# Two projection phases in front of attention: another order of the norm, the products and the small matmuls, with two product banks

**Trace summary.** One profiled execution on the slowest core, in us unless ns is written; L12 is line 12 of the kernel. 1 busy time (PEld: TensorE's weight loads), 2 busy tenths in 40 slices (PEclk: granted clock), 3 DMA queues, 4 the chain that ended last, 5 costly groups with the idle time before them and its releaser, 6 DMA issues. The chain is left out here.

```text
span 2708.0 us, 43742 instructions
## 1 busy us (share of the span) xinstructions
PE 2310.3 (85%) x16000; PEld 1491.2 (55%) x16000; DVE 1663.4 (61%) x2622; ACT 1205.3 (45%) x1731; POOL 865.4 (32%) x1226
## 2 busy tenths in 40 slices
PE   6758888888887799998995997878996999999952
PEld 4421221222121477775563765566775999999951
DVE  2768999999996533333763664553333666666634
ACT  1325888888887043442332333034542333333310
POOL 0441111111110022221443111006703666666556
PEclk9777999999999899999875999889997999999985
DMA  4452222222221200000233443430202222222124
GB/s 162 146 178 83 72 68 66 72 68 68 70 68 55 78 1 0 0 0 23 92 104 109 134 133 113 146 118 10 101 14 92 76 77 76 77 76 76 40 64 150
DMA packets 164917, 213.66 MB, mean 79 GB/s; under 512 B 24784, under 2 KB 123760, under 8 KB 161648
## 3 DMA queue, kind: packets, MB, share of 16 engines
q1 hardware_dynamic: 158576, 194.21, 22.1%
q0 software_dynamic: 6144, 16.79, 2.0%
HBM read 110.14 MB, written 99.61 MB: 77 GB/s over the span
## 5 line engine op out<-in xcount | busy, mean ns | idle before, releaser
L993 DVE TENSOR_REDUCE att_top<-att_ps_m 128x1 f32<-128x512 f32 x1024 | 635.6, 684 | 30.6 <-PE att_ps_m L903 29.5
L979 ACT ACTIVATE att_prob<-att_ps_s 128x1024 f32<-128x1024 f32 x512 | 502.9, 1024 | 94.1 <-PE att_ps_s L921 94.1
L903 PE MATMUL att_ps_m<-att_kx,att_qx 56*128 56x512 bf16 x1024 | 331.3, 393 | 87.4 <-DVE att_top L993 73.6
L921 PE MATMUL att_ps_s<-att_qx,att_kx 59*128 59x512 bf16 x1024 | 319.4, 387 | 2.1 <-ACT att_prob L979 1.8
L903 PEld LDWEIGHTS att_ps_m<-att_kx,att_qx 56*128 56x128 bf16 x1024 | 81.4, 93 | 421.8 <-DVE att_top L993 349.7
L2157 POOL TENSOR_TENSOR exp_hid_low<-exp_hid,exp_hid_high 128x256 fp32r<-128x256 f32 x320 | 245.5, 791 | 208.4 <-DVE exp_hid_high L2190 208.4
L933 PE MATMUL att_ps_o<-att_prob,att_v 128*32 128x512 f32 x2048 | 273.6, 606 | 0.8 <-ACT att_prob L979 0.5
L2190 DVE CAST exp_hid_high<-exp_hid 128x256 fp32r<-128x256 f32 x320 | 132.1, 424 | 135.5 <-ACT exp_hid L2120 133.8
L124 PE MATMUL exp_ps_h<-exp_x_low,exp_w_high 128*128 128x256 f32 x640 | 193.7, 303 | 2.8 <-POOL exp_w_low L2146 2.8
L2120 ACT ACTIVATE exp_hid<-exp_ps_h,exp_b 128x256 f32<-128x256 f32 x320 | 152.2, 476 | 87.7 <-PE exp_ps_h L126 80.2
L837 POOL TENSOR_TENSOR att_neg<-att_zero,att_top 128x16 f32<-128x16 f32 x64 | 14.2, 221 | 543.4 <-DVE att_top L993 543.4
(11 more groups left out here) (282 smaller groups left out, 5282.9 us busy)
## 6 DMA issues: line engine op xcount, KB each, us to landing
o_rows<-att_o SPq DMA_DIRECT2D x96, 256.0 KB, 2.2
exp_w<-in_exp_w SPq DMA_DIRECT2D x16, 1024.0 KB
att_qx<-q_parts SPq DMA_DIRECT2D x128, 112.0 KB
q_parts<-prj_parts SPq DMA_DIRECT2D x16, 768.0 KB, 3.6
att_qx<-q_parts SPq DMA_DIRECT2D x32, 384.0 KB
expert_rows<-row_zero SPq DMA_DIRECT2D x42, 256.0 KB, 3.0
exp_rows<-expert_rows SPq DMA_DIRECT2D x42, 256.0 KB
expert_out<-exp_y SPq DMA_DIRECT2D x40, 256.0 KB
```

The costliest lines, as they stand in the source:

```text
L903: pe.matmul(bank(step)[:, :], qx[u][lo:lo + DOT, jj, q * P:(q + 1) * P], kx[u][lo:lo + DOT, :], start=True, stop=True).then_inc(s_unit, 1)
L921: mm = pe.matmul(ps_s[half][:, j % HALF, :], kx[u][lo:lo + FULL, kt * P:(kt + 1) * P], qx[u][lo:lo + FULL, j // TILES, :], start=True, sto ...
L979: act.activation(prob[:, kt % 2, HALF * half:HALF * (half + 1), :], ps_s[half][:, :, :], ACT.Exp, scale=SCALE).then_inc(s_prob, 1)
L993: dve.tensor_reduce(top[n % 2][:, col:col + 1], bank(("top", UNITS * n + m))[:, :], AX.X, ALU.max).then_inc(s_top, 1)
```

**Timings so far.**

- median of 3 runs: 2709.3 us
- profiled execution, its own time: 2709.85 us
- its span in the profile: 2708.0 us
- granted TensorE clock, mean over the span: 0.921
- busy over the span: PE, DVE, ACT, POOL: 2310.3 us (85%), 1663.4 us (61%), 1205.3 us (45%), 865.4 us (32%)
- projection of layer 0, 60 to 180 us: PE, DVE busy, clock: 94.18 of 120 us, 95.74 of 120 us, 0.82
- projection of layer 1, 1320 to 1340 us: PE, DVE busy, clock: 18.61 of 20 us, 14.41 of 20 us, 0.83
- turn of tile 0 begins, layer 1, two batches running: 1332.72 us and 1353.48 us

**Reference program.**

```python
h = _layernorm(x) * (1 + scale) + shift          # modulation per batch
# layer 0: 32 heads of 8, 8 key heads
Q = (h @ Wq.T).reshape(b, s, H, D)
K = (h @ Wk.T).reshape(b, s, KVH, D)
V = (h @ Wv.T).reshape(b, s, KVH, D)
Q = x * cos + _rotate_half(x) * sin              # of Q, and the same of K
# layer 1: 16 heads of 16, 4 key heads, the same projections and rotation, then
q = q / jnp.linalg.norm(q, axis=-1, keepdims=True).clip(1e-12) * qk_temp[None]
k = k / jnp.linalg.norm(k, axis=-1, keepdims=True).clip(1e-12)
```

**Modification.** The norm's centred and squared values get two buffers and the mean a bank of its own; to make room there are two product banks for three. Centring batch b+2 moves from the end of VectorE's turn of batch b to right behind the turn of tile 0. A product is issued as its two halves (one per 128 input channels), with small matmuls between the halves: a part of the variance, the head sums, the turned V, a part of the spread. The head sums of tile 2 of one batch move into the first product of the next. ScalarE's order follows.

```diff
         wait(act, self.s_var, b - self.deep + 1)
         act.activation(self.sq[w][:, :, :], self.xc[w][:, :, :], ACT.Square).then_inc(self.s_squared, 1)
 
-    def pe_var(self, pe, b):
-        pe.wait_ge(self.s_squared, b + 1)
-        wait(pe, self.s_std, b)
-        for q in range(QT):
+    def pe_var(self, pe, b, tiles=range(QT)):
+        if 0 in tiles:
+            pe.wait_ge(self.s_squared, b + 1)
+            wait(pe, self.s_std, b)
+        for q in tiles:
             for c in range(DT):
                 mm = pe.matmul(self.ps_var[:, q:q + 1], self.sq[b % self.deep][:, c, q * P:(q + 1) * P], self.k.mean_of[:, 0:1],
                                start=(c == 0), stop=(c == DT - 1))
-        mm.then_inc(self.s_var, 1)
+        if QT - 1 in tiles:
...
         parts = [sb(pre + f"parts{t}", [P, PARTS, S], BF16) for t in range(ROT)]
         vT = sb(pre + "vT", [P, S])
         vpad = sb(pre + "vpad", [P, L.G, QT, VW])
-        ps_x = [ps(pre + f"ps_x{t}", [P, S]) for t in range(ROT)]
+        ps_x = [ps(pre + f"ps_x{w}", [P, S]) for w in range(2)]
         ps_v = ps(pre + "ps_v", [P, QT, 2 * KV])
-        norm = TokenNorm(k, pre + "ln", sb, ps, L.n, SA, CA, lambda b, c: h[b % 2][:, c, :], ones)
+        norm = TokenNorm(k, pre + "ln", sb, ps, L.n, SA, CA, lambda b, c: h[b % 2][:, c, :], ones, 2)
         s_w, s_tables = k.sem(pre + "weights_in"), k.sem(pre + "tables_in")
...
@@ -455,17 +457,21 @@
 
             @block.tensor
             def _(pe):
-                def product(b, t):
-
-                    if t == 0:
-                        pe.wait_ge(norm.s_h, b + 1)
-                    wait(pe, s_free, ROT * (b - 1) + t + 1)
-                    if t == DT:
-                        wait(pe, s_vT, b)
-                    for c in range(DT):
-                        lhs = wq[:, c, t * P:(t + 1) * P] if t < DT else wkv[:, c, :]
-                        mm = pe.matmul(ps_x[t][:, :], lhs, h[b % 2][:, c, :], start=(c == 0), stop=(c == DT - 1))
-                    mm.then_inc(s_prod, 1)
+                FRONT, BACK = range(QT // 2), range(QT // 2, QT)
+
+                def product(b, t, c):
+
+                    m = ROT * b + t
+                    if c == 0:
+                        if t == 0:
+                            pe.wait_ge(norm.s_h, b + 1)
+                        wait(pe, s_free, m - 1)
+                        if t == 1:
+                            wait(pe, s_vT, b)
+                    lhs = wq[:, c, t * P:(t + 1) * P] if t < DT else wkv[:, c, :]
+                    mm = pe.matmul(ps_x[m % 2][:, :], lhs, h[b % 2][:, c, :], start=(c == 0), stop=(c == DT - 1))
+                    if c == DT - 1:
+                        mm.then_inc(s_prod, 1)
 
                 def turn_v(b):
@@ -474,62 +480,79 @@
...
                     r = rows[t]
-                    pe.wait_ge(s_sq, ROT * b + t + 1)
-                    if t == 0:
-                        wait(pe, s_len, b)
-                    for q in range(QT):
+                    if 0 in tiles:
+                        pe.wait_ge(s_sq, ROT * b + t + 1)
+                        if t == 0:
+                            wait(pe, s_len, b)
+                    for q in tiles:
                         mm = pe.matmul(ps_s[:, q, :], sq[t][0:r, q * P:(q + 1) * P], by_head[t][0:r, :],
                                        start=(t == 0 and q == 0), stop=(t == ROT - 1 and q == QT - 1))
-                    mm.then_inc(s_sum, 1)
-
-                def spread(b, t):
+                    if QT - 1 in tiles:
+                        mm.then_inc(s_sum, 1)
+
+                def spread(b, t, tiles):
 
                     r = rows[t]
-                    pe.wait_ge(s_uscale, ROT * b + t + 1)
-                    wait(pe, s_unit, ROT * b + t)
-                    for q in range(QT):
+                    if 0 in tiles:
+                        pe.wait_ge(s_uscale, ROT * b + t + 1)
+                        wait(pe, s_unit, ROT * b + t)
+                    for q in tiles:
                         mm = pe.matmul(ps_n[0:r, q * P:(q + 1) * P], scale[t][:, q, :], k.ident[:, :], start=True, stop=True)
-                    mm.then_inc(s_spread, 1)
+                    if QT - 1 in tiles:
+                        mm.then_inc(s_spread, 1)
 
                 norm.pe_mean(pe, 0)
+                norm.pe_mean(pe, 1)
                 norm.pe_var(pe, 0)
                 pe.wait_ge(s_set, 4)
                 norm.pe_wide(pe, 0)
-                norm.pe_mean(pe, 1)
                 pe.wait_ge(s_w, 32)
                 if unit:
                     pe.wait_ge(s_tables, 16 * TABLES)
                 for b in range(B):
-                    product(b, 0)
-                    if b + 1 < B:
-                        norm.pe_var(pe, b + 1)
-                    product(b, 1)
-                    if b + 1 < B:
-                        norm.pe_wide(pe, b + 1)
-                    if unit and b > 0:
-                        spread(b - 1, 0)
-                    if b > 0:
-                        turn_v(b - 1)
-                    product(b, 2)
-                    if unit and b > 0:
-                        spread(b - 1, 1)
-                    if unit:
-                        head_sums(b, 0)
+                    more, old = b + 1 < B, unit and b > 0
+                    product(b, 0, 0)
+                    if old:
+                        head_sums(b - 1, 2, range(QT))
+                    elif more:
+                        norm.pe_var(pe, b + 1, FRONT)
+                    product(b, 0, 1)
+                    if more:
+                        norm.pe_var(pe, b + 1, range(QT) if old else BACK)
                     if b + 2 < B:
                         norm.pe_mean(pe, b + 2)
                     if unit:
-                        head_sums(b, 1)
-                    if unit and b > 0:
-                        spread(b - 1, 2)
+                        head_sums(b, 0, FRONT)
+                    product(b, 1, 0)
                     if unit:
-                        head_sums(b, 2)
+                        head_sums(b, 0, BACK)
+                    if b > 0:
+                        turn_v(b - 1)
+                    product(b, 1, 1)
+                    if old:
+                        spread(b - 1, 0, range(QT))
+                    if more:
+                        norm.pe_wide(pe, b + 1)
+                    if unit:
+                        head_sums(b, 1, FRONT)
+                    product(b, 2, 0)
+                    if unit:
+                        head_sums(b, 1, BACK)
+                    if old:
+                        spread(b - 1, 1, FRONT)
+                    product(b, 2, 1)
+                    if old:
+                        spread(b - 1, 1, BACK)
+                        spread(b - 1, 2, range(QT))
+                if unit:
+                    head_sums(B - 1, 2, range(QT))
                 turn_v(B - 1)
                 if unit:
                     for t in range(ROT):
-                        spread(B - 1, t)
+                        spread(B - 1, t, range(QT))
                 else:
                     pe.wait_ge(s_w2, 32)
                     for n in range(FT // 2):
@@ -544,8 +567,8 @@
                     n, r, x = ROT * b + t, rows[t], rot[b % 2][t]
                     dve.wait_ge(s_prod, n + 1)
                     wait(dve, s_rest, n + 1 - 2 * ROT)
-                    dve.stream_shuffle(swapped[t][0:r, :], ps_x[t][0:r, :], HALF_TURN).then_inc(s_swap, 1)
-                    dve.tensor_tensor(x[0:r, :], ps_x[t][0:r, :], cos[t // DT][0:r, :], ALU.mult).then_inc(s_free, 1)
+                    dve.stream_shuffle(swapped[t][0:r, :], ps_x[n % 2][0:r, :], HALF_TURN).then_inc(s_swap, 1)
+                    dve.tensor_tensor(x[0:r, :], ps_x[n % 2][0:r, :], cos[t // DT][0:r, :], ALU.mult).then_inc(s_free, 1)
                     dve.wait_ge(s_swap, n + 1)
                     dve.tensor_tensor(swapped[t][0:r, :], swapped[t][0:r, :], sin[t // DT][0:r, :], ALU.mult).then_inc(s_sin, 1)
                     dve.wait_ge(s_free, n + 1)
@@ -566,27 +589,28 @@
                     dve.tensor_tensor(x[0:r, :], x[0:r, :], ps_n[0:r, :], ALU.mult).then_inc(s_unit, 1)
 
                 norm.dve_centre(dve, 0)
+                norm.dve_centre(dve, 1)
                 norm.dve_diag(dve, 0)
                 norm.dve_scale(dve, 0)
-                norm.dve_centre(dve, 1)
                 dve.wait_ge(s_tables, 16 * TABLES)
                 for b in range(B):
+                    more, old = b + 1 < B, unit and b > 0
                     turn(b, 0)
-                    if unit and b > 0:
+                    if old:
                         invert(b - 1)
-                    if b + 1 < B:
+                    if b + 2 < B:
+                        norm.dve_centre(dve, b + 2)
+                    if more:
                         norm.dve_diag(dve, b + 1)
                     turn(b, 1)
-                    if unit and b > 0:
+                    if more:
```

(75 more changed lines are left out.)

**Outcome.** New time over old: 1.028, so slower.

The kernel with the change takes 2784.9 us (median of 4 executions, 2766.75 to 2803.6) where the kernel before takes 2709.35 us: ratio 1.028, 95% interval 1.020 to 1.037. It is slower by 76 us, far over the range given.

What follows compares the result with a forecast made beforehand. Layer 0 was bounded by waits and the lower clock, layer 1 by a loop the new order ties. 2709 - 4 (layer 0) + 14 (layer 1) + 2 (starts) = 2721, leaned back to 2717 us; range 2694 to 2736.

Steps and rivals of the forecast that it cites:

- The side: Whole kernel: slower, chance 0.48, at 2717 us from 2709; faster had 0.24, within 0.3% had 0.28.
- the price of layer 1's new order: Layer 1 projection: about 23 us a batch where it took 20.8, 7 times about 2 us, 14 us lost.
- the sign of layer 0: Layer 0 projection: a batch goes from 17.4 to likeliest 16.8 us, 4 us gained in all.
- the wait for the variance: Layer 0, VectorE: idle about 3.1 us a batch because the variance waits for a late centring, which the change removes.
- TensorE's idle time: Layer 0: TensorE, with only wide and product 2 to do after turn 1, will idle about 3.5 us.
- the lower clock: Layer 0, TensorE: 15 us a batch at the full clock, 17 to 18 with a slow stretch as before.
- the start, priced at 1 us: Start of each projection phase: mean 1 and centre 1 ahead of variance 0 cost 1 us per phase.
- the best case for the clock: Both projections: small matmuls among large ones keep TensorE at 2.4 GHz, giving 2688 us; faster had chance 0.24.
- The rival forecast: Both projections: TensorE keeps 2.4 GHz, layer 0 15 us and layer 1 20 us a batch, 2688 us; faster 0.24.
- The forecast was a loop: Layer 1: 14.3 us from turn 1's start, then 7.5 us of TensorE, about 22 us a batch at full clock.
- the second part: Layer 1 loop: variance, mean, sums, turned v and product 1, 7.5 us of TensorE until turn 1 starts again.
- the first part: Layer 1 loop: from turn 1's start through scale, turn 2 and head sums to product 0's second half, 14.3 us.

**Why the prediction was wrong.**

The side was right and the size was not: 2717 us was forecast, slower by 8, and it came out at 2784.9, slower by 76, far over the upper bound of 2736. The step that failed is the price of layer 1's new order, 14 us forecast and 49 measured; the sign of layer 0 was wrong as well, a gain of 4 us forecast and a loss of 8 measured.

The main cause, stated outright: in layer 1 the change puts the head sums (small matmuls over the square of each rotated tile) ahead of the next product in TensorE's queue. The sums need the square by ScalarE of a tile that VectorE has rotated (its "turn"), and the turn needs the product before. So TensorE waits for VectorE and ScalarE, and then VectorE waits for TensorE, tile after tile. That move alone, made for tiles 0 and 1 in the kernel before, lengthened the part of the program with layer 1's projection by 40.5 us, where the whole change costs 49.0 us there (that kernel took 2749.5 against 2712.7 us). With the sums of all three tiles put back, in a kernel that kept the two product banks and had the other moves of layer 1 mostly undone, this part became 27.6 us shorter, that of the kernel before within 1 us, and a batch went from 24.1 to 20.4 us.

The sums were not put back alone in the change as it stands, so their part of its 49 us is not one number: moved first they cost 40.5 us, taken out last they gave back 27.6, and the other moves undone before them gave back 20.4 together. In a steady batch of the change itself TensorE waits 1.1 us for the square of tile 2, 2.1 us for GpSimd and 0.9 us for VectorE's use of the last spread (the matmuls that lay the scale factors over the rows), and little for the square of tile 1. When one of the other moves was undone, its wait for the squares grew, from 9.3 us in 120 to 14.5 and 15.0; in the kernel before and in the one with the sums back it has none.

Point by point:

- **Layer 0 was forecast to gain 4 us at 16.8 us a batch; it lost 8.** The order was read rightly: the wait for the variance went, and TensorE's idle time moved ahead of product 0 (2.84 us in the trace, about 3.5 forecast). The term that was mis-sized is the lower clock. It was taken to cost about as much as before. With the change the granted clock was 0.71 in place of 0.81, the half product took 1.8 to 2.1 us, the mean 3.76, and a batch 18.7 and 19.1 us. With filler matmuls in the gap the clock was 0.97 and a batch 13.82 us. With layer 0 changed alone the same code ran at 0.77 and took just the 16.8 us forecast, five batches in a row, which a second traced kernel with this code did not do; it still ended 4 us late, as the start, priced at 1 us, put the second turn of tile 0 some 8 us later than before (4 us in the change). The Trainium skill, TensorE: Matmul & The Clock Gate, section "HAM oscillation — how this bites in real kernels", says that long enough idle stretches in a loop make each next burst start at the slow clock. The half product behind the gap of 2.84 us took 1.83 us, at the lower clock, which agrees; with each product kept whole one came behind a gap of 3.14 us at the full clock (1.98 us for the whole product), so the gap alone does not decide it.
- **Small matmuls inside a product were named as the best case for the clock; they were not.** The rival forecast (full clock, 15 us a batch in layer 0, 20 in layer 1) fell. With the small matmuls put behind whole products, layer 0 took 14.1 to 14.7 us in five of seven batches, at a clock of 0.89, and its end came 15 us earlier than in the change. Mixing delays the product by the small matmuls, and the clock was lower with it; the two parts were not told apart.
- **Layer 1 was forecast at 22 us a batch at full clock, 23 with part of it slow; it took 23.2 to 27.4.** The forecast was a loop: 14.3 us from the turn of tile 1 through the scaling, the turn of tile 2 and its head sums to the end of product 0, then 7.5 us of TensorE's queue (variance, mean, sums, turned V, product 1) until the turn of tile 1 can start again. A steady batch of the trace has 17.6 and 9.7 us. That the order ties such a loop was right, and it is the cause. But a wait for the square was seen only for tile 2, inside product 0; the sums of tiles 0 and 1 were counted with their work alone. Nor was what the lower clock does in the second part in the sum: variance and mean stood in the 7.5 us at about 1.95 us each, and they took 3.41 and 3.61 us. In the first part the turn of tile 1 took 4.05 us where 2.6 were laid down: while GpSimd made its scale matrices (1398.46 to 1401.98 us), two VectorE operations of 0.7 us took 1.38 and 1.35. The 20.8 us of the kernel before was also one pair of batches; they run from 19.9 to 22.8.
- **A chain through GpSimd was not seen.** ScalarE's cut of tile 2 (into its bf16 parts) had moved behind the square of the centred values, which now waits for the early centring; GpSimd waits for it and makes the scale matrices late, and the spread of tile 0 waits 2.14 us. With the cut moved ahead the part of the program with layer 1's projection took 7.1 us less.
- **The early mean** stands between product 0 and product 1. Put back in layer 1 alone it gave 15.4 us; put back in a kernel with whole products, together with the cut and the multiplication to unit length, the three gave nothing (5.5 us more in layer 1's part). The losses do not add. That the head sums held the batch then is what the next runs bear out: with them put back too, it fell by 3.7 us.
- **The banks.** Two product banks for three are no cost that shows: with the order of layer 1 mostly back, and two banks and the second buffer kept, its part took 1267.5 us, before 1266.5. Layer 0 of the same kernel, with whole products and the early centring, ended 6 us before the old one.
- **Nothing was forecast outside the projections' batches.** From the last turn of tile 0 to the attention output of layer 1 the change took 10 us more than before; no run tells why. A further 32 us of the profiled execution lie in the token rows phase, nearly all of it at the lower clock. It also came with layer 1's old projection, and two kernels traced with layer 1's new projection, one with the gaps filled and one with the cut moved ahead, went without it, so it does not hang on layer 1's new order.

**What to carry to other kernels.**

An in-order queue makes every wait in it a wait of all that stands behind. Before a small operation is moved ahead of a large one to fill time, ask what it waits for: here sums of 1 us, moved ahead of products that could have started, made three engines take turns and cost 40.5 us in eight batches. Lay a loop out for every tile and not for the one that looks worst, and price it at the lower clock as well as at the full one; where the gap cannot be closed, cheap matmuls in it may give back more than they take, and in layer 0 they gave back 21.5 us.

**What the runs showed of the hardware.**

- TensorE busy without a pause can stay at the lower clock. In the token rows phase of the change (variance matmuls of one output column, gate matmuls of eight, transposes, mean) the trace shows 10.00 busy of 10.00 us at a granted clock of 0.50, from 1821 us to 1896 us; in the kernel before the same work ran at 1.00 from 1770 to 1800 us, also 10.00 busy of 10.00 us. With layer 0's projection alone changed, a traced execution of 2755.75 us had the phase at the lower clock, and the other four took 2721 to 2725 us: one program seems to do either, though only one of its executions was traced. The Trainium skill, TensorE: Matmul & The Clock Gate, section "What's actually happening", says that activity releases the throttle; here a queue without idle time did not, and the measurement decides.
- VectorE was held by GpSimd. In a kernel with whole products, and in layer 1 the mean, the centring, the cut and the multiplication to unit length in their old places, this VectorE operation took 3.38 us, where its median is 0.69 us in the kernels before and after:

```profile
1361.18 1.15 POOL L738 TENSOR_TENSOR prj_parts<-prj_rest,prj_parts 64x512 bf16<-64x512 f32 x1 [0.73 <-ACT prj_parts L633]
...
1362.09 3.38 DVE L331 TENSOR_TENSOR prj_ln_diag<-ident,prj_ln_rstd 128x512 f32<-128x512 f32 x1
...
1362.29 2.63 POOL L725 TENSOR_TENSOR prj_unit_scale<-prj_inverse,prj_temp 128x512 f32<-128x512 f32 x3
```

The Trainium skill, SBUF — State Buffer, section "SBUF: two separate sides", says that VectorE with two inputs in SBUF and GpSimd take a shared pair of ports by an exclusive lock. The trace agrees with such a lock: GpSimd was inside one operation when VectorE's began, went on with three more, and VectorE's ended 0.55 us behind the last of them. VectorE's next turn waited 1.78 us longer for product 1, so this did not set the length of the batch.
